# Softmax denominators of a cross-attention: TensorE with a block of ones in four column quarters, in place of GpSimd's running sums

### Which function is being tuned?

```
q = l @ Wq
kv_in = jnp.concatenate([x, l], axis=1)
kv = kv_in @ Wkv
k, v = jnp.split(kv, 2, axis=-1)
...
w = jnp.einsum('bhqd,bhkd->bhqk', q * scale, k * scale)
w = jax.nn.softmax(w.astype(jnp.float32), axis=-1).astype(q.dtype)
out = jnp.einsum('bhqk,bhkd->bhqd', w, v)
```

### Which lines change?

GpSimd no longer adds banks. In the weighing, after each group of four tiles, TensorE multiplies those same tiles by a block of ones, 32 columns wide, each tile into another quarter of 32 partitions of the second half of `turn_bank1`, accumulated over the nine groups. VectorE copies the four partial sums (each repeated over 32 partitions) to SBUF, and one matmul against a block of 1/32 adds the four and spreads the result.

```diff
--- before.py
+++ after.py
@@ -174,6 +174,7 @@
         woC = [PT[:, :, :].rearrange("p a b -> p (a b)").rearrange("p (h n) -> p h n", n=D),
                RV[:, 4352:6400].rearrange("p (h n) -> p h n", n=D)]
         acc = RV[:, 6400:7424].rearrange("p (u k) -> p u k", u=2)
+        part = acc[:, 1, 0:P]
         run_max = RK[:, 6912:7424]
         half_max = RK[:, 7424:7680]
         diag = RK[:, 7680:7936]
@@ -199,6 +200,7 @@
         c_acc = sem("c_acc")
         c_weighed = sem("c_weighed")
         c_sum = sem("c_sum")
+        c_part = sem("c_part")
         c_recip = sem("c_recip")
         c_out = sem("c_out")
 
@@ -696,28 +698,10 @@
                     pool.tensor_tensor(QP[:, u, :], qC, sel64[:, u:u + 1].broadcast_to([P, S]), ALU.mult)\
                         .then_inc(q_ready, 1)
 
-            def bank_c(u, n):
-                return scoreC[:, u, 2 * n:2 * n + 2, :].rearrange("p k q -> p (k q)")
-
-            def sums_c(g, u):
-
-
-                pool.wait_ge(c_sum, g + 1)
-                pool.sem_inc(waited, 1)
-                for n in range(1, NSB):
-                    pool.wait_ge(c_exp, g * NSG + n // 2 + 1)
-                    if n > 1:
-                        pool.wait_ge(c_acc, g * (NSB - 1) + n - 1)
-                    pool.tensor_tensor(acc[:, u, :], bank_c(u, 0) if n == 1 else acc[:, u, :], bank_c(u, n), ALU.add)\
-                        .then_inc(c_acc, 1)
-
             queries_c(0, NKT - 1)
-            sums_c(0, 0)
+            pool.memset(part, 1.0 / 32).then_inc(c_part, 1)
             with pool.Fori(1, PAIRS) as p:
                 queries_c(p)
-                sums_c(2 * p - 1, 1)
-                sums_c(2 * p, 0)
-            sums_c(B * H - 1, 1)
 
 
             pool.wait_ge(sq_out, DC)
@@ -1246,15 +1230,18 @@
                     j = k % 2
                     mm = pe.matmul(OP[64 * j:64 * j + 64, 0:S], valC[:, k, 64 * u:64 * u + 64], scoreC[:, u, k, :],
                                    start=k < 2, stop=k >= NKC - 2, skip_group_check=True)
+                    if k % 4 == 3 or k == NKC - 1:
+                        for i in range(k % 4 + 1):
+                            kk = k // 4 * 4 + i
+                            mm = pe.matmul(TP[1][32 * i:32 * i + 32, S:2 * S], ones[:, 0:32], scoreC[:, u, kk, :],
+                                           start=kk < 4, stop=kk >= NKC - 4, skip_group_check=True)
                 mm.then_inc(c_weighed, 1)
 
             def sum_c(g, u):
 
-                pe.wait_ge(c_acc, (g + 1) * (NSB - 1))
-                for k in range(2):
-                    mm = pe.matmul(TP[1][:, 0:S], ones[:, :], acc[:, u, k * S:(k + 1) * S],
-                                   start=(k == 0), stop=(k == 1))
-                mm.then_inc(c_sum, 1)
+                pe.wait_ge(c_part, 1)
+                pe.wait_ge(c_acc, g + 1)
+                pe.matmul(TP[1][:, 0:S], part, acc[:, 0, 0:S], start=True, stop=True).then_inc(c_sum, 1)
 
             def project_out(b, heads):
 
@@ -1734,6 +1721,8 @@
                         .then_inc(c_sub, 1)
 
             def out_c(g, h):
+                dve.wait_ge(c_weighed, g + 1)
+                dve.tensor_copy(acc[:, 0, 0:S], TP[1][:, S:2 * S]).then_inc(c_acc, 1)
                 dve.wait_ge(c_sum, g + 1 + 2)
                 dve.reciprocal(recip, TP[1][:, 0:S]).then_inc(c_recip, 1)
                 dve.wait_ge(c_recip, g + 1)
```

### What did one profiled run look like?

How to read it: one execution, slowest core, us unless ns; L and a number is a source line. 1 busy time by engine, 2 the same in 40 slices (tenths; PEclk the granted TensorE clock), 3 DMA queues, 4 the chain that set the end, 5 groups by cost and what they waited for, 6 DMA issues and landing times.

```text
span 2588.6 us, 49329 instructions
## 1 busy us (share of the span) xinstructions
PE 2321.6 (90%) x15776; PEld 1648.5 (64%) x15776; DVE 1812.0 (70%) x2835; ACT 1446.3 (56%) x2523; POOL 1228.7 (47%) x997
## 2 busy tenths in 40 slices
PE   7899998899995228999999999999999999997889
PEld 4566655566653214776778767777777677875775
DVE  3577762677756985678788787858787788875522
ACT  4588884588872331555646556546556464553421
POOL 2245452345544570355647465547566574655100
PEclk9899999899998558999999999999999999998859
DMA  6211105211102340000000000200000000001000
GB/s 220 108 46 50 46 22 188 104 47 46 48 17 74 134 164 33 7 7 0 6 6 6 0 6 6 71 1 7 7 6 6 0 6 6 6 0 46 36 1 8
DMA packets 51722, 103.52 MB, mean 40 GB/s; under 512 B 5497, under 2 KB 37548, under 8 KB 47404
## 3 DMA queue, kind: packets, MB, share of 16 engines
q1 hardware_dynamic: 51628, 102.33, 11.6%
HBM read 80.03 MB, written 22.28 MB: 40 GB/s over the span
## 4 chain that ended last, share of the span: by engine, by line
PE 62%; DVE 30%; issue 3%; ACT 2%; DMA 2%; DVEq 0%; POOL 0%; SPq 0%; ACTq 0%; POOLq 0%
DVE RK L1721 21%; PE proj_bank L1189 19%; PE score_bank L1060 6%; PE score_bank L1236 5%; PE turn_bank L1073 4%; PE proj_bank L1073 4%; PE out_bank L1086 4%; PE score_bank L1086 3%; PE score_bank L1267 1%; DVE RS L338 1%; DVE RS L1590 1%; PE score_bank L1351 1%; PE turn_bank L1037 1%; DVE RV L1555 1%; DMA QR<-query_parts 1%
## 5 line engine op out<-in xcount | busy, mean ns | idle before, releaser
L711 POOL TENSOR_TENSOR RV<-RV,RS 128x512 f32<-128x512 f32 x480 | 708.9, 1477 | 54.0 <-ACT RS L886 16.8
L1721 DVE TENSOR_TENSOR RK<-RK,RS 128x512 f32<-128x512 f32 x480 | 589.6, 1228 | 51.6 <-ACT RS L915 4.7
L1236 PE MATMUL score_bank<-QR,RK 128*128 128x256 f32 x2176 | 475.7, 379 | 0.0
L1236 PEld LDWEIGHTS score_bank<-QR,RK 128*128 128x128 f32 x2176 | 412.9, 190 | 55.8 <-POOL QR L696 0.3
L1483 DVE CUSTOM_DVE_ANT_0 RS<-score_bank,RX 128x512 f32<-128x512 f32 x512 | 352.1, 689 | 113.5 <-PE score_bank L1060 106.3
L1733 DVE TENSOR_TENSOR RS<-RS,turn_bank 128x1024 f32<-128x1024 f32 (+1 forms) x288 | 311.6, 1156 | 115.4 <-PE turn_bank L1202 115.4
L915 ACT ACTIVATE RS<-score_bank 128x512 f32<-128x512 f32 x544 | 313.8, 596 | 57.3 <-PE score_bank L1236 46.7
L786 ACT ACTIVATE RS<-RS,nmax 128x1024 f32<-128x1024 f32 x256 | 292.2, 1141 | 25.7 <-DVE nmax L1488 25.7
L886 ACT ACTIVATE RS<-RS 128x1024 f32<-128x1024 f32 (+1 forms) x288 | 288.3, 1001 | 3.1 <-DVE RS L1733 2.6
L1247 PE MATMUL out_bank<-RS,RV 128*64 128x256 f32 x2176 | 244.3, 383 | 2.5 <-ACT RS L886 2.5
L1189 PE MATMUL proj_bank<-RK,RX 128*128 128x128 f32 x2048 | 235.8, 276 | 0.5 <-DVE X L399 0.5
(11 more groups left out here) (262 smaller groups left out, 3102.5 us busy)
## 6 DMA issues: line engine op xcount, KB each, us to landing
key_parts<-RK SPq DMA_DIRECT2D x32, 384.0 KB, 2.6
RK<-key_parts SPq DMA_DIRECT2D x32, 384.0 KB
RX<-ctxT_dram SPq DMA_DIRECT2D x8, 1024.0 KB, 10.2
RS<-mask_dram SPq DMA_DIRECT2D x4, 2048.0 KB, 11.1
RK<-key_parts SPq DMA_DIRECT2D x32, 256.0 KB
RX<-ctx_dram SPq DMA_DIRECT2D x16, 512.0 KB, 3.9
context_normed<-RX SPq DMA_DIRECT2D x16, 512.0 KB, 2.6
RX<-context_normed SPq DMA_DIRECT2D x16, 512.0 KB, 7.4
```

Source lines behind the costliest of these rows:

```text
L711: pool.tensor_tensor(acc[:, u, :], bank_c(u, 0) if n == 1 else acc[:, u, :], bank_c(u, n), ALU.add)\
L1236: mm = pe.matmul(SP_[n % 3][:, k * S:(k + 1) * S], keyC[:, (2 * n + k) * P:(2 * n + k + 1) * P], QP[:, u, :], start=True, stop=True)
L1721: dve.tensor_tensor(run_max, bank_c(u, 0) if n == 1 else run_max, bank_c(u, n), ALU.max)\
```

### How long did it take before?

| what | value |
|---|---|
| time, median of 3 runs | 2586.91 us (2585.51 to 2591.12) |
| span of the profiled execution | 2588.6 us |
| busy over the span: TensorE, VectorE, ScalarE, GpSimd | 2321.6, 1812.0, 1446.3, 1228.7 us |
| 1900 to 2100 us: TensorE, VectorE, ScalarE, GpSimd busy; granted clock | 194.36, 158.31, 115.92, 120.14 us; 1.00 |
| GpSimd's additions of banks (L711) | 480 at 1477 ns and 32 at 1279 ns, 749.8 us in all |
| VectorE's running maxima (L1721) | 480 at 1228 ns, 589.6 us in all |
| GpSimd's sums of the head weighed at 1624.89 us | 1606.01 to 1629.69 us |

### What did the forecast say?

TensorE was taken to bound the second cross-attention: nine quarter groups add 5.1 us a head, 1.25 us come back, so 3.85 us a head, 123 us over 32 heads, plus a microsecond or two: 2712 us, range 2665 to 2765.

### Did it help?

The kernel now needs 6.1% more time.

The changed kernel takes 2746.53 us (median of 3 runs, 2744.12 to 2747.92) against 2586.91 us before. The ratio is 1.061, with a 95% interval of 1.0595 to 1.0629: 159.6 us slower. The profiled execution has a span of 2742.3 us.

The account below looks back on a forecast made before the run.

Parts of the forecast that it names:

- Which engine bounds: Second cross-attention: TensorE sets the pace, busy 194.4 of 200 us at the full clock.
- a wait of 1.31 us a head: Before each head's turn of the maxima TensorE idles 1.31 us, because VectorE's running maximum ends late.
- Four tiles side by side: Quarter matmuls on TensorE: if four column tiles run together, a group costs 0.436 us; mere pairs would lose about 200 us.
- The price of a change: Quarter groups on TensorE: changing tiles adds 0.13 us a group, so nine groups cost 5.1 us a head.
- a price on both sides: Alternative for the quarter groups: a tile-changing price on both sides of each group, a loss of about 160 us.
- its central 123 us: Second cross-attention: the path grows by 3.85 us a head, 123 us over 32 heads.
- What is given back: From the old sum to the turn: 2.44 us shrinks to some 1.2 us, giving back 1.25 us a head.
- The new stretch: Before the turn: drain of the weighing, PSUM copy (about 0.4 us), hand-over and one matmul (0.44 us), some 1.2 us.
- Why the old wait vanishes: Before the turn: TensorE's 1.31 us idle goes since the maxima, 0.70 us each without GpSimd, end soon after the scores.
- The end of the layer: End of the stage: it gains a microsecond or two.

### Why was the prediction right in its direction, and what in it was off?

**The main cause.** The kernel lost 159.6 us because the sums of the exponentials moved from GpSimd to TensorE, which has next to no free time in this layer (194.4 us busy of 200 before), and because they were cut into nine groups of another tile shape inside the weighing. With eight of a head's nine groups left out and all else of the change kept, the kernel took 2564.2 us, 182 us less than the changed kernel and 25 us less than the kernel before that ran beside it (2589.55 us): the groups are more than the whole loss. With the same matmuls gathered in one block behind the weighing it took 2669.5 us: 77 us, about half of the loss, is the price of changing between half tiles (the weighing's 64 columns) and quarter tiles (the sums' 32), not of the sums. The other half, 82.6 us, is the sums' own time on TensorE, less what the rest of the change gives back (by estimate 3.7 us of quarters and one change of 0.14 us, less 1.47 us given back, 76 us over 32 heads).

**Which engine bounds.** The forecast took TensorE's path as the one that sets the pace, with a wait of 1.31 us a head for VectorE's running maxima as the exception. For the changed kernel that held: over two of its heads the chain that ended last is TensorE's but for 1.0% in the new copy and 0.4% in which nothing was waited for, and 146.1 of the 153.7 us between the two spans lie between the first and the last turn of the maxima, 4.87 us a head. For the kernel before it is only nearly so: there the chain ran through those maxima (47.4% of it over two heads), and TensorE's own work was shorter by the wait. The forecast had the wait in its sum, so this did not move its number.

**Four tiles side by side.** The forecast put 0.436 us on a group of four quarter matmuls, the time of one full-width matmul. That held: gathered in one block, 34 of them took 4.1 us to the start of the copy that waits for them, where pairs would need 7.5; 8.5 groups of 0.436 us are 3.7 us, and the start of the copy comes only some time after the last of them.

**The price of a change: the term that was too small.** The forecast read 0.13 us from the first attention's quarter matmuls and charged it once a group, nine times 0.57 us, 5.1 us a head. The pause stands on both sides of each group: 0.14 us more before the quarters, 0.13 us after them, 0.70 us a group, and about 6.3 us a head. The kernel with all quarters in one block gives 0.144 us a change (2.30 us a head for 16 changes fewer). The size of one change was right and the count was about half (9 instead of 17): the time from the first of a group to the next matmul, from which it was read, holds only the seam behind the group. The forecast named a price on both sides as a possibility at "about 160 us" of loss, and 159.6 us was measured; its central 123 us was too low by 37, and the second side alone is 8 x 0.14 x 32 = 36 us. The smaller misses below (7 us more given back, some 3 us more at the end) largely cancel. That the time fell inside the stated range, 2665 to 2765 us, rests on its being wide enough for the second seam, not on the central sum.

By the Trainium skill (TensorEngine Tiling (Array Packing), section Tiling Modes), a change of the tiling mode drains TensorE, while a change of tile alone does not. The times in the traces agree with both halves: with sums in halves, of the weighing's own shape, the groups followed each other every 0.86 us without a pause, and with quarters each seam cost 0.13 to 0.14 us. That it is a drain which fills this time, no trace here shows.

**What is given back.** The forecast said 1.25 us a head; 1.47 us was measured (the kernel with one group left: 0.77 us a head shorter than before, with 0.70 us of quarters in it). The new stretch of copy, hand-over and one matmul takes the 1.2 us expected: in the kernel with one group left, the last 60 weighing records, 0.110 us each, would be through at 1618.1 us by estimate, and the turn started at 1619.30. The old wait was sized well too, 1.31 us in the head that was read and 1.36 us over 31 turns. What the forecast did not count stands behind the turn: before, TensorE's next matmul started 0.27 and 0.47 us after it in two heads, and 0.22 us in both heads with one group left. Why was not looked into.

**Why the old wait vanishes.** Here the reason given fails. The forecast said that TensorE's idle time before the turn would go because the maxima, free of GpSimd, end soon after the scores. They do (692 ns each instead of 1228), but the changed kernel needs no such help: with GpSimd's sums put back beside TensorE's, the maxima were as slow as before and the kernel took 2746.3 us, the same. TensorE's block of weighing and sums, 13.3 us from its first record to the last quarters where the weighing alone took 7.5, covers the slow maxima by itself. That the release matters while the block is short was not tried, but an estimate from the traces says so: before, with the slow maxima, the turn came 24.70 us after a head's scores began (1610.12 to 1634.82), and with one group left 24.18 us after (1595.12 to 1619.30), so there the slow maxima would hold the turn back by some 0.5 us a head.

**The end of the layer.** The forecast let it gain a microsecond or two (its 2712 us is 2 us above 2587 + 123, so it added them). All that follows the last turn grew by 5.2 us. The last head has its nine groups of quarters like every other: from its first weighing record to the output projection TensorE took 9.94 us before (2355.47 to 2365.41) and 16.55 us after (2504.44 to 2520.99), 6.6 us more. Nothing hid them. In both kernels this weighing began at a granted clock of 0.50, the lower level (1.2 GHz), after TensorE had idled twice, about 3 us for ScalarE's step on the maximum and 2.5 us for the first exponentials; with the quarters it stayed there until about 2510.3 us, for two groups.

### What carries over to other kernels?

Before work is moved from one engine to another, look which one ends last in that stage, and by how much. VectorE's maxima ended last by 1.3 us a head, so no relief of VectorE could give back more than about that, and in the changed kernel 749 us less on GpSimd and 259 us less on VectorE were worth nothing. Each group of 0.70 us on TensorE, which stood right behind, came out whole. Matmuls of few columns do share the array, and in one unbroken block of the same shape four cost what one full matmul costs; interleaved with matmuls of another shape, each group pays at both seams, so put them in one block, or keep the neighbour's shape. And when a small price is read from one row, count at how many seams it will stand.

### What did the runs show of the hardware?

- A change between tiles of 64 and of 32 columns costs 0.14 us (halves to quarters) and 0.13 us (quarters to halves) at full granted clock, 0.144 us by the difference of two kernels over 30 heads.
- Quarter matmuls of 256 float32 columns of data, alternating over four tiles, sustain about 0.06 us a record (68 in 4.1 us, the last one's latency included), loads of their 32 columns included; a full-width record takes 0.218 us.
- Half-tile matmuls that alternate between two banks in groups of four take 0.108 us a record, and 0.110 us when they stay in one bank. Why, was not looked into.
- VectorE's maximum of two 128x512 float32 operands in SBUF takes 0.70 us alone and 1.59 us while GpSimd adds operands of the same size.
